# Native float32 projections, and another order of first and late work, in an AdaLN block with linear attention and an FP4 feed-forward

**Profile.** How to read it: one execution, slowest core, us unless ns; L and a number is a source line. 1 busy time by engine, 2 the same in 40 slices (tenths; PEclk the granted TensorE clock), 3 DMA queues, 4 the chain that set the end, 5 groups by cost and what they waited for, 6 DMA issues and landing times.

```text
span 209.8 us, 3517 instructions; the slowest of 8 cores (207.0 to 209.8 us)
## 1 busy us (share of the span) xinstructions
PE 171.7 (82%) x1208; PEld 138.3 (66%) x1208; DVE 154.8 (74%) x340; ACT 111.0 (53%) x217; POOL 128.1 (61%) x183
## 2 busy tenths in 40 slices
PE   0386999864997674998999998969877998999775
PEld 0363767643786552776977776848666886888654
DVE  0567879999576699726486579759895798967871
ACT  2269685890778962656366527531553354354420
POOL 5315646688243589360308389887789998756480
PEclk9999999997999796699999999996996999999999
DMA  5999910000000000000000000000000000000001
GB/s 114 292 244 361 281 75 2 3 2 0 0 0 3 0 0 0 3 0 0 3 3 3 0 3 0 3 0 0 0 5 2 25 25 0 28 25 0 25 27 53
DMA packets 6678, 8.44 MB, mean 40 GB/s; under 512 B 514, under 2 KB 5506, under 8 KB 6660
## 3 DMA queue, kind: packets, MB, share of 16 engines
q1 hardware_dynamic: 6240, 7.67, 12.1%
q10 hardware_dynamic: 420, 0.54, 0.8%
HBM read 7.16 MB, written 1.05 MB: 39 GB/s over the span
## 4 chain that ended last, share of the span: by engine, by line
PE 46%; DVE 21%; POOL 11%; issue 8%; ACT 7%; DMA 6%; POOLq 0%; SPq 0%; ACTq 0%; DVEq 0%
PE banks L960 10%; PE banks L821 6%; DMA phiT<-x_first 6%; PE banks L798 4%; PE banks L983 3%; PE banks L933 3%; DVE qs L1093 3%; PE banks L831 3%; PE banks L871 3%; PE banks L849 3%; PE banks L862 3%; POOL f_ha L453 3%; DVE qa L1096 2%; POOL f_hv L466 2%; PE banks L894 2%
## 5 line engine op out<-in xcount | busy, mean ns | idle before, releaser
L412 POOL TENSOR_SCALAR_AFFINE_SELECT sT<-sT 128x1024 f32<-128x1024 f32 x8 | 8.7, 1093 | 21.3 <-ACT sT L636 21.2
L960 PE MATMUL banks<-guH,f_xqTH 128*128 128x512 f32 (+1 forms) x48 | 20.0, 416 | 0.7 <-DVE f_xqTL L1272 0.7
L960 PE MATMUL banks<-guH,f_xqTL 128*128 128x512 f32 (+1 forms) x48 | 19.2, 399 | 0.0
L960 PE MATMUL banks<-guL,f_xqTH 128*128 128x512 f32 (+1 forms) x48 | 19.1, 399 | 0.0
L983 PE MATMUL banks<-wdH,hTH 128*128 128x256 f32 (+1 forms) x48 | 15.0, 312 | 1.3 <-DVE hTL L1225 1.2
L395 POOL TENSOR_TENSOR guL<-gu_whole,guH 128x512 fp32r<-128x512 f32 (+1 forms) x8 | 9.7, 1212 | 9.4 <-ACT gu_whole L551 9.4
L466 POOL TENSOR_TENSOR f_hv<-f_h,f_hr 128x704 f32<-128x704 f32 (+2 forms) x10 | 11.5, 1148 | 5.5 <-DVE f_hr L1281 5.5
L453 POOL TENSOR_TENSOR f_ha<-f_ha,f_hnsc 128x704 f32<-128x704 f32 (+2 forms) x10 | 11.8, 1183 | 4.9 <-DVE f_ha L1261 4.4
L688 ACT ACTIVATE f_h<-banks 128x704 f32<-128x704 f32 x8 | 6.1, 759 | 15.5 <-PE banks L960 15.5
L821 PE MATMUL banks<-hTH,wqkvH 128*128 128x512 f32 x16 | 8.1, 504 | 6.7 <-issue 6.5
L1135 DVE SCALAR_TENSOR_TENSOR phiT<-banks,bqk,ex 128x512 f32<-128x512 f32 x8 | 6.0, 751 | 10.2 <-ACT ex L603 10.2
(11 more groups left out here) (180 smaller groups left out, 590.1 us busy)
## 6 DMA issues: line engine op xcount, KB each, us to landing
phiT<-x_first SPq DMA_DIRECT2D x2, 512.0 KB, 8.8
X<-x_own SPq DMA_DIRECT2D x2, 512.0 KB, 12.6
wmod_sb<-wmod SPq DMA_DIRECT2D x1, 1024.0 KB, 13.1
out<-X SPq DMA_DIRECT2D x8, 128.0 KB, 1.7
raw_d<-w_down SPq DMA_DIRECT2D x1, 704.0 KB, 11.0
raw_gu<-w_gate SPq DMA_DIRECT2D x1, 640.0 KB, 11.1
raw_gu<-w_up SPq DMA_DIRECT2D x1, 640.0 KB, 11.0
wmod_sb<-wmod SPq DMA_DIRECT2D x1, 512.0 KB, 7.3
```

The lines of the kernel that those rows point to most:

```text
L412: nc.gpsimd.affine_select(out=b, in_=b, compare_op=ALU.is_ge, fill=0.0, base=0, pattern=[[0, HPC], [1, P]], channel_multiplier=-1).then_in ...
L960: last = nc.tensor.matmul(banks[:, 3 * p + piece, 0:w], x[:, p, kc, :], g[:, kc, lo:lo + w], start=(n == 0), stop=(n == len(products) - 1))
```

**Starting point.**

| | before |
|---|---|
| median of 3 runs | 213.47 us (213.2 to 221.21) |
| the profiled execution | 211.48 us |
| its span on the slowest core | 209.8 us (cores 207.0 to 209.8) |
| TensorE matmuls busy | 171.7 us (82%) |
| VectorE busy | 154.8 us (74%) |
| GpSimd busy | 128.1 us (61%) |
| ScalarE busy | 111.0 us (53%) |

**Computes.**

```python
h = layernorm(x) * (1 + ca) + sa                       # sa, ca, ga, sb, cb, gb = silu(c) @ wmod
q, k = elu(h @ Wq.T + bq) + 1, elu(h @ Wk.T + bk) + 1  # 16 heads of 16
v = h @ Wv.T + bv
kv, ks = cumsum(k outer v), cumsum(k)                  # over the tokens
x = x + ga * ((q . kv / (q . ks + 1e-6)) @ Wo.T + bo)  # |ga|, |gb| at least 0.25
h = layernorm(x) * (1 + cb) + sb
# fp4(): blocks of 16, scale = max|.| / 6, rounded to the FP4 grid, in float32
g = silu(fp4(h) @ fp4(w_gate).T) * (fp4(h) @ fp4(w_up).T)   # D = 256, FF = 704
x = x + gb * (fp4(g) @ fp4(w_down).T)
```

**Modification.** The query, key and value projections take float32 operands directly: one native product in the place of three float32r ones, so the split of their weights and of the normed input goes, with its copies on ScalarE and its subtractions on VectorE and GpSimd. The first norm runs on VectorE, and half of the first modulation. The key and value weights are loaded from the SyncE queue, behind the first columns of wmod. The bias product comes last in a projection. Eighteen small matmuls run ahead of the first work. The ten weight units start at slots 0, 1, 3, 4, 6, 8, 9, 10, 11 and 12 (in the kernel before one a slot from slot -1, with the last two at slot 9); the jobs that transpose them reach to slot 15; in every slot of VectorE they stand behind the attention. The guarded gain row moves from slot 9 to slot 5. The small scalings around the layer norm's power move from GpSimd to VectorE. Buffers of the feed-forward are laid out anew.

```diff
-GAIN_SLOT = PAST + 1
+GAIN_SLOT = 5
...
-LATE = FC + DC
-SCALE_IN, DIVIDE_IN, ROUND_IN, FINISH_IN = ({k + lag: [k] for k in range(FC)} for lag in range(-1, 3))
+UNIT_SLOT = (0, 1, 3, 4, 6, 8, 9, 10, 11, 12)
+SCALE_IN, DIVIDE_IN, ROUND_IN, FINISH_IN = ({slot + lag: [k] for k, slot in enumerate(UNIT_SLOT)} for lag in (0, 0, 1, 2))
 ABS_IN = dict(ROUND_IN)
-SCALE_IN |= {FC - 1: [FC], FC: [FC + 1], PAST + 1: list(range(LATE, UNITS))}
-DIVIDE_IN |= {FC: [FC], FC + 1: [FC + 1], PAST + 1: list(range(LATE, UNITS))}
-for late_table, slot in ((ABS_IN, PAST), (ROUND_IN, PAST + 1), (FINISH_IN, PAST + 1)):
-    late_table |= {slot: list(range(FC, LATE)), slot + 1: list(range(LATE, UNITS))}
-WEIGHT_JOBS_IN = {4: [("gu", 0, 0, 0)], 5: [("gu", 0, 1, 0), ("gu", 0, 0, 1)], 6: [("gu", 0, 1, 1)], 7: [("gu", 1, 0, 0)],
-                  8: [("gu", 1, 1, 0)], 9: [("gu", 1, 0, 1), ("gu", 1, 1, 1)], 10: [("wd", 0)], 11: [("wd", 1), ("wd", 2)]}
-STATS_IN, RSTD_IN, NORM_IN = {-1: 2, 0: 3}, {0: 2, 1: 3}, {3: 2, 8: 3}
+WEIGHT_JOBS_IN = {4: [("gu", 0, 0, 0)], 5: [("gu", 0, 1, 0)], 6: [("gu", 0, 0, 1), ("gu", 0, 1, 1)], 9: [("gu", 1, 0, 0)],
+                  10: [("gu", 1, 1, 0)], 11: [("gu", 1, 0, 1), ("gu", 1, 1, 1)], 13: [("wd", 0)], 15: [("wd", 1), ("wd", 2)]}
+STATS_IN, NORM_IN = {0: 2, 1: 3}, {3: 2, 6: 3}
+WARM_UP = 18
...
-        wqkvH, wqkvL = (sb(n, [P, DC, 3 * D], F32R) for n in ("wqkvH", "wqkvL"))
+        wqkv = sb("wqkv", [P, DC, 3 * D])
...
-        hTH, hTL = (sb(n, [P, 2, DC, GW], F32R) for n in ("hTH", "hTL"))
+        hT = sb("hT", [P, 2, DC, GW])
+        hqTH, hqTL = (sb(n, [P, 2, FC, P], F32R) for n in ("hqTH", "hqTL"))
...
             sp.dma_start(wmod_sb[:, :, 0:2 * D], wmod[:, 0:2 * D].rearrange("(j p) d -> p j d", p=P)).then_inc(in_mod[0], 16)
+            sp.dma_start(wqkv[:, :, D:3 * D], wqkvT[:, D:3 * D].rearrange("(j p) d -> p j d", p=P)).then_inc(in_kv, 16)
...
-                pool.wait_ge(S["stats_ready"], g + 1)
-                nc.gpsimd.tensor_scalar(var_eps[:, g], mv[:, g, :, 1], 1.0, LN_EPS, ALU.mult, ALU.add).then_inc(S["ve_ready"], 1)
-                nc.gpsimd.tensor_scalar(nmean[:, g], mv[:, g, :, 0], -1.0, 0.0, ALU.mult, ALU.add)
                 pool.wait_ge(S["ve_ready"], g + 1)
                 nc.gpsimd.tensor_tensor(rstd[:, g], var_eps[:, g], mhalf[:], ALU.pow).then_inc(S["rstd_ready"], 1)
-                pool.wait_ge(S["rstd_ready"], g + 1)
-                nc.gpsimd.tensor_tensor(nmr[:, g], nmean[:, g], rstd[:, g], ALU.mult).then_inc(S["nmr_ready"], 1)
...
-            def query_weights_low():
-                pool.wait_ge(W["qH_ready"], 1)
-                nc.gpsimd.tensor_tensor(wqkvL[:, :, 0:D], w_raw[:, :, 0:D], wqkvH[:, :, 0:D], ALU.subtract).then_inc(W["qL_ready"], 1)
...
                     if s == FFN_SLOT - FFN_LEAD:
+                        pool.wait_ge(S["kvproj_ready"], PAST)
+                        pool.wait_ge(W["rows_ready"], 2)
+                    if s == FFN_SLOT:
                         pool.wait_ge(W["guL_ready"], GU_JOBS)
                         pool.wait_ge(W["wdL_ready"], WD_JOBS)
...
-            def key_value_weights_high():
-                act.wait_ge(in_kv, 16)
-                nc.scalar.activation(wqkvH[:, :, D:3 * D], w_raw[:, :, D:3 * D], ACT.Copy).then_inc(W["kvH_ready"], 1)
-            def query_weights_high():
-                act.wait_ge(in_q, 16)
-                nc.scalar.activation(wqkvH[:, :, 0:D], w_raw[:, :, 0:D], ACT.Copy).then_inc(W["qH_ready"], 1)
...
-                for target in (ex[:, ch, :], hTH[:, g % 2, ch, :]):
-                    last = nc.scalar.activation(target, work("front", g, f"xT{ch}"), ACT.Identity,
-                                                scale=mod_f[:, 2 + ch:3 + ch], bias=mod_f[:, ch:ch + 1])
-                last.then_inc(S["hTH_ready"], 1)
+                nc.scalar.activation(hT[:, g % 2, ch, :], work("front", g, f"xT{ch}"), ACT.Identity,
+                                     scale=mod_f[:, 2 + ch:3 + ch], bias=mod_f[:, ch:ch + 1]).then_inc(S["hT_ready"], 1)
...
-            norm(0)
-            key_value_weights_high()
             modulate(0, 0)
-            modulate(0, 1)
             norm(1)
...
                 b = take(BANK[("kv", t)], (S["kpast_ready"], t + 1))
+                tok = slice(k * P, (k + 1) * P)
+                if t == 0:
+                    pe.wait_ge(in_kv, 16)
+                if k == 0:
+                    pe.wait_ge(S["hT_ready"], 2 * g + 2)
+                for kc in range(DC):
+                    nc.tensor.matmul(b, hT[:, g % 2, kc, tok], wqkv[:, kc, D:3 * D], start=(kc == 0), stop=False)
                 if t == 0:
                     pe.wait_ge(W["kvb_parts_ready"], 1)
-                tok = slice(k * P, (k + 1) * P)
-                nc.tensor.matmul(b, onesR[:], kvb_parts[:], start=True, stop=False)
-                for kc in range(DC):
-                    if t == 0:
-                        pe.wait_ge(W["kvL_ready"], 1)
-                    if k == 0:
-                        pe.wait_ge(S["hTL_ready"], 2 * g + kc + 1)
-                    for n, (x, w) in enumerate(((hTH, wqkvH), (hTH, wqkvL), (hTL, wqkvH))):
-                        last = nc.tensor.matmul(b, x[:, g % 2, kc, tok], w[:, kc, D:3 * D],
-                                                start=False, stop=(kc == DC - 1 and n == 2))
-                last.then_inc(S["kvproj_ready"], 1)
+                nc.tensor.matmul(b, onesR[:], kvb_parts[:], start=False, stop=True).then_inc(S["kvproj_ready"], 1)
...
                     if j == 0:
-                        pe.wait_ge(S["hTL_ready"], 2 * g + 2)
-                        pe.wait_ge(W["qL_ready"], 1)
-                    products = [(w, x, kc) for kc in range(DC) for w, x in ((wqkvH, hTH), (wqkvH, hTL), (wqkvL, hTH))]
-                    for n, (w, x, kc) in enumerate(products):
-                        last = nc.tensor.matmul(b, w[:, kc, j * P:(j + 1) * P], x[:, g % 2, kc, :],
-                                                start=(n == 0), stop=(n == len(products) - 1))
+                        pe.wait_ge(S["hT_ready"], 2 * g + 2)
+                        pe.wait_ge(in_q, 16)
+                    for kc in range(DC):
+                        last = nc.tensor.matmul(b, wqkv[:, kc, j * P:(j + 1) * P], hT[:, g % 2, kc, :],
+                                                start=(kc == 0), stop=(kc == DC - 1))
                     last.then_inc(S["qk_ready"], 1)
                 elif job in ("v0", "v1"):
                     j = int(job[1])
                     b = take(bank, (S["vext_ready"], 2 * o + j + 1))
                     for k in range(2):
                         tok = slice((2 * j + k) * P, (2 * j + k + 1) * P)
-                        products = [(x, w, kc) for kc in range(DC) for x, w in ((hTH, wqkvH), (hTH, wqkvL), (hTL, wqkvH))]
-                        for n, (x, w, kc) in enumerate(products):
-                            last = nc.tensor.matmul(b[:, k * D:(k + 1) * D], x[:, g % 2, kc, tok], w[:, kc, 2 * D:3 * D],
-                                                    start=(n == 0), stop=(n == len(products) - 1))
+                        for kc in range(DC):
+                            last = nc.tensor.matmul(b[:, k * D:(k + 1) * D], hT[:, g % 2, kc, tok], wqkv[:, kc, 2 * D:3 * D],
+                                                    start=(kc == 0), stop=(kc == DC - 1))
                     last.then_inc(S["v_full"], 1)
...
+            pe.wait_ge(W["consts"], 7)
+            for _ in range(WARM_UP):
+                nc.tensor.matmul(banks[:, 7, 0:P], ident[:], causal[:], start=True, stop=True)
             for job in JOBS[-1]:
...
-            def key_value_weights_low():
-                dve.wait_ge(W["kvH_ready"], 1)
-                nc.vector.tensor_tensor(wqkvL[:, :, D:3 * D], w_raw[:, :, D:3 * D], wqkvH[:, :, D:3 * D],
-                                        ALU.subtract).then_inc(W["kvL_ready"], 1)
...
                     last = nc.vector.bn_aggr(mv[:, g, k, :], bnst[:, k, :])
                 last.then_inc(S["stats_ready"], 1)
-            def low(g, ch):
-                dve.wait_ge(S["hTH_ready"], 2 * g + ch + 1)
-                nc.vector.tensor_tensor(hTL[:, g % 2, ch, :], ex[:, ch, :], hTH[:, g % 2, ch, :],
-                                        ALU.subtract).then_inc(S["hTL_ready"], 1)
+                dve.wait_ge(S["stats_ready"], g + 1)
+                nc.vector.tensor_scalar(var_eps[:, g], mv[:, g, :, 1], LN_EPS, None, ALU.add).then_inc(S["ve_ready"], 1)
+            def norm_shift(g):
+                dve.wait_ge(S["rstd_ready"], g + 1)
+                nc.vector.scalar_tensor_tensor(out=nmr[:, g], in0=mv[:, g, :, 0], scalar=-1.0, in1=rstd[:, g],
+                                               op0=ALU.mult, op1=ALU.mult).then_inc(S["nmr_ready"], 1)
+            def first_norm():
+                dve.wait_ge(S["rstd_ready"], 1)
+                for k in range(GT):
```

(96 more changed lines are left out.)

2 lines of the change are left out of this document (removed).

**Predicted.** VectorE was taken to set the pace ahead of the own tiles, TensorE to be the busy engine in the own slots. Gains of 8 + 7 + 1 less costs of 4 + 4 gave 8 us: 213.5 to 205.5 us, range 198 to 212.

**After the run.** The edit cost 4.0% of the run time.

The change makes the kernel slower: 220.99 us (220.1 to 221.56) against 213.33 us in the same runs, a ratio of 1.0396 with a 95% interval of 1.0354 to 1.0438.

A forecast was written before the change was run, and what follows sets the result against it.

The forecast's parts named there:

- most fits into the gaps, but late states and masks should cost 4 us: Own slots: five weight units, about 12 us of VectorE, come there and mostly fit its idle time; cost 4 us.
- the 8 us expected in the slots ahead of the own tiles: Slots ahead of the own tiles: with VectorE relieved of subtractions, TensorE runs nearly gapless; 8 us less.
- the 4 us that the sum set aside for TensorE's extra time: Whole kernel: of TensorE's extra 7 us, some 4 land where it then sets the pace.
- The price of the native projections: Projections: two native products of 512 columns take some 1.72 us against 1.38; about 7 us more TensorE work.
- The gain from work ahead of a mask: From 69.93 us to the mask at 78.71: VectorE's rounding, scaling and gain row move elsewhere; 7 us less.
- the opening: Start of the kernel: shorter by one modulation without its subtraction; 1 us less.
- The feed-forward: From 134 us on: keeps its length.
- The way to the other side: Whole kernel: TensorE's 7 and VectorE's 12 us all come through against 16 gained, 216.5 us; slower by over 2%: chance 0.10.

**Why the prediction was wrong.**

**The main cause.** The kernel got slower because late weight work was put into the last attention slots at places where the next slot's attention had to wait for it. On core 0, the slowest one, the stretch from slot 11 to the first feed-forward product grew from 37.7 to 52.6 us, more than the change gained elsewhere. Moving one piece of it, the split of the last two w_down jobs, ahead of the feed-forward's first stages in ScalarE's and VectorE's streams took the kernel from 221 to 215.25 us. The new schedule alone, put into the kernel before with its old projections, made that one slower by 2.9%. With the old schedule put back and the native projections kept, the median span of a core was 208.9 us, against 209.4 before the change and 216.3 after it; only spans show this, for that kernel's time of 224.42 us was set by cores at a mean granted clock of 0.81 to 0.84.

**The step that failed: "most fits into the gaps, but late states and masks should cost 4 us".** VectorE's 12 us of late work were set against its idle share in the own slots, 3.4 of 10 us, and what would not fit was priced at 4 us; the stretch grew by 14.9. The amount was the smaller part: with the two items below moved, and the same work to do, the stretch was 5.2 us longer than before (42.9 us), while slots 8 to 11 lost 4.3 us of their gain. What that rest is made of was not taken apart. What cost most was the place of two items. A subtraction that gives both shared PSUM banks back stood in VectorE's stream behind the feed-forward's first stages: TensorE was idle for 4.30 us, then ran at the low clock; from the scores of slot 15 to the feed-forward it took 7.2 us more than before, of which the move took back 5.3. A reciprocal that GpSimd needed stood at the end of VectorE's slot: through GpSimd and ScalarE it held TensorE for 2.94 us and cost 4.5 us in slot 12; with the reciprocal a slot ahead that slot fell from 9.9 to 5.3 us, though the kernel gained only 2.2, which is not clear of noise. The Trainium skill ("PSUM — Partial Sum Buffer", Engine vs sequencer instructions) says that the queues of ScalarE, VectorE and GpSimd are strictly first in, first out; the trace agrees: nothing that the subtraction needed kept it after ScalarE's copies, which began at 132.04 us and took 1.17, but it began at 134.74.

**A second step failed by about as much: the 8 us expected in the slots ahead of the own tiles did not come.** The prediction took VectorE, busy for 18.8 of 20 us there, as what sets the pace, and counted on 8 us less once it was relieved. From the first projection to slot 8 the kernel needs 52.8 us against 47.3: a miss of 13.5 us, or 9.5 if the 4 us that the sum set aside for TensorE's extra time belong here; the late work missed by 10.9. So moving the late work's two waits out of the way did not bring the gain: the two executions with both moved that can be compared took 214.12 and 215.26 us, those of the kernel before beside them 211.79 and 211.89. VectorE was indeed relieved from 35 to 45 us (4.45 of 10 us busy, where it had 9.79; from 45 to 55 us hardly, 8.80 and 8.97), but behind it stood TensorE, which then worked without a gap. With float32r projections and the new schedule the stretch took 46.0 us, so the relief was worth 1.3 us and not 8, and the native products with the rest of the new opening cost the other 6.8. The forecast read a high VectorE share as the whole limit and did not ask how long TensorE alone would need there. Part of the 6.8 us is clock: from 24 to 35 us TensorE was granted 0.50 of its clock, and a projection took 3.62 us where 1.72 is its time at the full clock. In the same execution the three cores that were granted 0.72 to 0.78 in that window needed 49.6 to 49.9 us for the stretch, and the five granted 0.50 to 0.54 needed 51.8 to 52.8; so by an estimate from these some 2.9 of the 6.8 us on core 0 are clock. With the old schedule put back and the native projections kept, six cores took 49.9 to 51.8 us.

**The price of the native projections was right.** Two native products of 512 columns take 1.72 us, as estimated from the output projection's 0.86 us, against 1.38 for six float32r ones. That TensorE's extra time would land in part only was too kind for these early slots.

**The gain from work ahead of a mask was right, the opening better than thought.** The rounding and the gain row that stood ahead of a mask (slot 9's, not the first one as the prediction said) were put at 7 us; slots 8 to 11 got 8.6 us shorter. The opening gave 4.2 us (3.0 by the medians of the eight cores), not 1; VectorE's first statistics also began 1.5 us sooner (5.29 against 6.78 us), on the arrival of x.

**The feed-forward** was said to keep its length; from its first product it took 77.3 us against 75.6. That was not taken apart.

**The way to the other side** was named, late work and TensorE's extra time coming through against the gain, but priced at 216.5 us by adding busy time. A sum of busy times does not hold an idle wait with the slower clock behind it, here 4.30 us and the 2.5 us that the next three groups took longer.

**What to carry to other kernels.**

Idle time of an engine is no room for late work until it is known where in that engine's program order the work would stand, and who waits for what it releases: here one 1.40 us piece of VectorE work, moved by a few instructions together with the ScalarE copies ahead of it, was worth 5.7 us. A job that takes the last shared buffers must give them back before the next stage asks for one, so its release belongs ahead of any work that can wait. Before relieving the engine that looks busiest, add up what the next one needs in the same stretch alone.

**What the runs showed of the hardware that was not expected.**

An idle wait of TensorE is paid twice when the clock falls. After 4.30 us idle the three groups of slot 16 took 1.92, 1.92 and 1.95 us; after 1.56 us idle, in the kernel with the split moved, 1.06, 1.08 and 1.13. That is the lower of the two levels, 1.2 in the place of 2.4 GHz. The same wait need not cost the same: after 2.94 us in slot 12 the changed kernel went on at half speed (2.04 us for an output projection), and the kernel with the split moved, on the same core after the same 2.94 us, at full speed (1.10 us). It differs even between the cores of one execution: in the changed kernel all eight waited 2.93 to 2.95 us there, six went on at half speed and two at full speed. The Trainium skill ("TensorE: Matmul & The Clock Gate", Part 1: The HAM clock gate) says that the clock is set by how busy the engine has been recently; the rows agree, with the full clock after 1.56 us idle and the lower one after 4.30, and they leave open what decided after 2.94. It is also what a spread between cores with one program looks like: with the new schedule alone, spans of 210.6 to 217.2 us in one execution, where the two longest are those of the two cores that went on at half speed after 2.74 us idle in slot 12.
